# The down product of the experts: plain float32 operands in place of split float32r parts

## The edit

The transposed hidden rows are copied once, by ScalarE, as float32 into `hidT`. The down product is four float32 matmuls of 128 columns with the weights `wd` as they were loaded. The split weights `wds` with their four casts (VectorE) and four subtractions (GpSimd), the lower rows `hl`, and the addition `outx` are gone, with their semaphores.

```diff
@@ -103,7 +103,6 @@
         wguh = sb("wguh", [P, G, 2 * EF], F32R)
         wgul = sb("wgul", [P, G, 2 * EF], F32R)
         wd = sb("wd", [P, G, NC, D])
-        wds = sb("wds", [P, G, NC, 2, D], F32R)
 
         xin = [sb(f"xin{r}", [P, NT, D]) for r in range(R1)]
         xres = [sb(f"xres{r}", [P, NT, D]) for r in range(R1)]
@@ -188,9 +187,7 @@
         silu_first = sb("silu_first", [P, 1])
         act_g = [sb(f"act_g{r}", [P, EF]) for r in range(2)]
         hid = [sb(f"hid{r}", [P, EF]) for r in range(2)]
-        hh = [sb(f"hh{r}", [P, EF], F32R) for r in range(2)]
-        hl = [sb(f"hl{r}", [P, EF], F32R) for r in range(2)]
-        outx = sb("outx", [P, D])
+        hidT = [sb(f"hidT{r}", [P, EF]) for r in range(2)]
         outb = [sb(f"outb{r}", [P, D]) for r in range(R2)]
 
         bank = [ctx.enter_context(nc.psum_tensor(f"bank{i}", [P, 512], F32)) for i in range(8)]
@@ -275,10 +272,8 @@
         silu_done = sem("silu_done")
         h_done = sem("h_done")
         hT_ready = sem("hT_ready")
-        hh_done = sem("hh_done")
-        hl_done = sem("hl_done")
+        hT_done = sem("hT_done")
         y_ready = sem("y_ready")
-        out_part = sem("out_part")
         out_done = sem("out_done")
         out_sent = [sem(f"out_sent{r}") for r in range(R2)]
 
@@ -480,11 +475,8 @@
                                    allow_small_or_imprecise_dtypes=True).then_inc(slots_numbered, 1)
 
             def lower_weights(g):
-                pool.wait_ge(wh_done, 2 * g + 1)
+                pool.wait_ge(wh_done, g + 1)
                 nc.gpsimd.tensor_tensor(wgul[:, g, :], wgu[:, g, :], wguh[:, g, :].bitcast(F32),
-                                        ALU.subtract).then_inc(wl_done, 1)
-                pool.wait_ge(wh_done, 2 * g + 2)
-                nc.gpsimd.tensor_tensor(wds[:, g, :, 1, :], wd[:, g, :, :], wds[:, g, :, 0, :].bitcast(F32),
                                         ALU.subtract).then_inc(wl_done, 1)
 
             attention_steps(step)
@@ -642,7 +634,7 @@
                     act.wait_ge(hT_ready, n.count(1, 1))
                     if n.has(2):
                         act.wait_ge(y_ready, (n - 2).count(1, 1))
-                    nc.scalar.activation(hh[n.buf % 2][:, :], ps_ht[:, :], ACT.Copy).then_inc(hh_done, 1)
+                    nc.scalar.activation(hidT[n.buf % 2][:, :], ps_ht[:, :], ACT.Copy).then_inc(hT_done, 1)
 
             def tail(s):
                 if s == 1:
@@ -846,7 +838,6 @@
             def upper_weights(g):
                 dve.wait_ge(e_in[g], 16 * 3)
                 nc.vector.tensor_copy(wguh[:, g, :], wgu[:, g, :]).then_inc(wh_done, 1)
-                nc.vector.tensor_copy(wds[:, g, :, 0, :], wd[:, g, :, :]).then_inc(wh_done, 1)
 
 
 
@@ -1107,11 +1098,6 @@
                     dve.wait_ge(yh_done, n.count(1, 1))
                     nc.vector.tensor_tensor(yl[n.buf % 2][:, :], ps_y[:, 0:P], yh[n.buf % 2][:, :].bitcast(F32),
                                             ALU.subtract).then_inc(yl_done, 1)
-                if slot_live(s, 1):
-                    n = s - 1
-                    dve.wait_ge(hh_done, n.count(1, 1))
-                    nc.vector.tensor_tensor(hl[n.buf % 2][:, :], ps_ht[:, :], hh[n.buf % 2][:, :].bitcast(F32),
-                                            ALU.subtract).then_inc(hl_done, 1)
                 if slot_live(s, 0):
                     dve.wait_ge(silu_done, s.count(1, 1))
                     dve.wait_ge(u_ready, s.count(1, 1))
@@ -1127,9 +1113,7 @@
                     dve.wait_ge(y_ready, n.count(1, 1))
                     if n.has(R2):
                         dve.wait_ge(out_sent[n.buf], (n - R2).round * 16 + 16)
-                    nc.vector.tensor_tensor(outx[:, :], ps_out[:, D:2 * D], rowin[n.buf][:, 0:D], ALU.add).then_inc(out_part, 1)
-                    dve.wait_ge(out_part, n.count(1, 1))
-                    nc.vector.tensor_tensor(outb[n.buf][:, :], ps_out[:, 0:D], outx[:, :], ALU.add).then_inc(out_done, 1)
+                    nc.vector.tensor_tensor(outb[n.buf][:, :], ps_out[:, 0:D], rowin[n.buf][:, 0:D], ALU.add).then_inc(out_done, 1)
 
             expert_steps(dve, step2, tail)
 
@@ -1312,7 +1296,7 @@
             transpose_x2(Turn(R1, 0, B - 1))
             positions(Turn(R1, 0, B - 2))
 
-            pe.wait_ge(wl_done, 2 * G)
+            pe.wait_ge(wl_done, G)
             pe.wait_ge(first_table, FIRST_TABLE)
             pe.wait_ge(s_masked, B * NT)
             pe.wait_ge(x2T_done, B)
@@ -1347,7 +1331,7 @@
                     here = isinstance(s.trip, int), s.off - 2
                     gd = loaded[here] if here in loaded else group_of(s - 2)
                 if slot_live(s, 2):
-                    pe.wait_ge(hl_done, (s - 2).count(1, 1))
+                    pe.wait_ge(hT_done, (s - 2).count(1, 1))
                 if slot_live(s, 1):
                     n = s - 1
                     pe.wait_ge(h_done, n.count(EPG, EPG))
@@ -1369,13 +1353,9 @@
 
 
                     for c in range(NC):
-                        hi, lo = hh[n.buf % 2][:, c * P:(c + 1) * P], hl[n.buf % 2][:, c * P:(c + 1) * P]
-                        wdc = wds[:, bass.ds(gd, 1), c, :, :].rearrange("p g v d -> p (g v) d")
-                        if c == NC - 1:
-                            nc.tensor.matmul(ps_out[:, 0:D], lo, wdc[:, 0, :], start=False, stop=False)
-                        last = nc.tensor.matmul(ps_out[:, 0:2 * D], hi, wdc, start=c == 0, stop=c == NC - 1)
-                        if c < NC - 1:
-                            nc.tensor.matmul(ps_out[:, 0:D], lo, wdc[:, 0, :], start=False, stop=False)
+                        last = nc.tensor.matmul(ps_out[:, 0:D], hidT[n.buf % 2][:, c * P:(c + 1) * P],
+                                                wd[:, bass.ds(gd, 1), c, :].rearrange("p g d -> p (g d)"),
+                                                start=c == 0, stop=c == NC - 1)
                     last.then_inc(y_ready, 1)
 
             def tail(s):
```

## What the kernel has to compute

```python
def reference(x, W, macro_w, micro_w, gate_w, up_w, down_w):   # x is 16 x 512 x 128, float32
    x = x + attention(layernorm(x), W)
    # mixture of experts, 4 groups of 2 experts, model width 128, hidden width 256
    xf = layernorm(x).reshape(T, D)                # T = 8192 tokens
    macro_scores = sigmoid(xf @ macro_w)           # the best group of 4
    ...
    w = (macro_full[:, :, None] * micro_full).reshape(T, NUM_EXPERTS)
    gate = silu(einsum('td,edf->tef', xf, gate_w))
    up = einsum('td,edf->tef', xf, up_w)
    h = gate * up
    out = einsum('te,tef,efd->td', w, h, down_w)   # the down product
    return x + out.reshape(B, S, D)
```

## Baseline

| quantity | value |
|---|---|
| median of the timed runs | 409.37 us |
| the profiled execution: its time, its span | 411.65 us, 409.8 us |
| busy: TensorE, VectorE, ScalarE, GpSimd | 373.1, 312.7, 226.3, 251.5 us |
| down product, TensorE busy: `hh` x268, `hl` x201 + x67 | 73.0 us, 45.1 + 18.5 us |
| VectorE `hl` (128x512) x67, mean of one | 46.3 us, 691 ns |
| VectorE `outb` addition (128x128) x67, mean of one | 291 ns (median), `outx` likewise one of 0.28 us |
| idle time of TensorE from 200 to 400 us that a wait explains | 3.0 us |
| last down product starts, last addition starts | 397.58 us, 399.88 us |

### Its profile

The page is one execution under the profiler, slowest core; times in us unless marked ns, Lnnn a source line. Parts: engine busy times, 40 slices in busy tenths (PEclk is TensorE's granted clock), DMA queues, the critical chain, the costliest instruction groups (busy, mean ns, idle before and its releaser), DMA issues. The chain is left out here.

```text
span 409.8 us, 9280 instructions
## 1 busy us (share of the span) xinstructions
PE 373.1 (91%) x2315; PEld 294.5 (72%) x2315; DVE 312.7 (76%) x1400; ACT 226.3 (55%) x577; POOL 251.5 (61%) x305
## 2 busy tenths in 40 slices
PE   5679989999999999894999999999999999999980
PEld 4446657777777777673678888888878888888860
DVE  3298999999999988885498877777777777777750
ACT  3358778788887887652544444444445454544420
POOL 5179758888888887775735845454544545454430
PEclk9969999999999999995599999999999999999995
DMA  9902112222223110020101211111121111111100
GB/s 236 314 8 74 48 31 80 85 90 91 81 88 99 59 61 29 29 80 25 48 21 54 68 54 40 56 42 54 53 62 49 53 38 48 45 51 40 39 22 7
DMA packets 36897, 26.14 MB, mean 64 GB/s; under 512 B 4711, under 2 KB 34792, under 8 KB 36848
## 3 DMA queue, kind: packets, MB, share of 16 engines
q1 hardware_dynamic: 31840, 16.69, 15.1%
q0 software_dynamic: 4192, 8.66, 6.0%
q10 hardware_dynamic: 816, 0.20, 0.3%
HBM read 16.40 MB, written 9.33 MB: 63 GB/s over the span
## 5 line engine op out<-in xcount | busy, mean ns | idle before, releaser
L502 POOL DMA_INDIRECT out_dram<-outb,rowin x67 | 68.1, 1016 | 91.0 <-DVE outb L1132 86.9
L1113 DVE TENSOR_TENSOR hl<-bank,hh 128x512 fp32r<-128x512 f32 x67 | 46.3, 691 | 46.9 <-ACT hh L645 46.7
L1376 PE MATMUL bank<-wds,hh 128*128 x268 | 73.0, 324 | 1.1 <-DVE outb L1132 1.1
L433 POOL DMA_INDIRECT sorted_rows<-row,place x64 | 63.1, 986 | 17.4 <-issue 16.1
L1325 PE MATMUL bank<-wguh,yh 128*128 x134 | 65.5, 489 | 0.0
L634 ACT ACTIVATE yh<-bank 128x128 fp32r<-128x128 f32 x67 | 18.6, 278 | 74.8 <-PE bank L1338 74.8
L1121 DVE SCALAR_TENSOR_TENSOR hid<-act_g,rowin,bank 128x256 f32<-128x256 f32 x134 | 57.9, 473 | 2.1 <-PE bank L1327 2.0
L639 ACT ACTIVATE act_g<-bank 128x512 f32<-128x512 f32 x67 | 40.1, 598 | 30.7 <-PE bank L1327 30.7
L1327 PE MATMUL bank<-wguh,yl 128*128 x134 | 54.3, 405 | 0.0
L1376 PEld LDWEIGHTS bank<-wds,hh 128*128 128x128 f32 x268 | 51.0, 190 | 4.2 <-issue 1.2
L1326 PE MATMUL bank<-wgul,yh 128*128 x134 | 54.1, 404 | 0.0
(11 more groups left out here) (163 smaller groups left out, 854.1 us busy)
## 6 DMA issues: line engine op xcount, KB each, us to landing
rowin<-sorted_rows SPq DMA_DIRECT2D x67, 68.0 KB, 1.9
xin<-in_L_attn_x_dram SPq DMA_DIRECT2D x16, 256.0 KB, 2.9
xres<-in_L_attn_x_dram SPq DMA_DIRECT2D x16, 256.0 KB
out_dram<-outb,rowin POOLq DMA_INDIRECT x67, 2.4
wgu<-in_L_ffn_gate_w_dram SPq DMA_DIRECT2D x4, 256.0 KB, 6.2
wgu<-in_L_ffn_up_w_dram SPq DMA_DIRECT2D x4, 256.0 KB, 6.0
wd<-in_L_ffn_down_w_dram SPq DMA_DIRECT2D x4, 256.0 KB, 6.2
sorted_rows<-row,place POOLq DMA_INDIRECT x64
```

The costliest lines, as they stand in the source:

```text
L433: nc.gpsimd.indirect_dma_start(out=scratch, out_offset=bass.IndirectOffsetOnAxis(ap=place[n.buf][:, i:i + 1], axis=0), in_=row[n.buf][:, i ...
L502: nc.gpsimd.indirect_dma_start(out=out_d.rearrange("b s d -> (b s) d"), out_offset=bass.IndirectOffsetOnAxis(ap=rowin[s.buf][:, TOKEN:TOKE ...
L1113: nc.vector.tensor_tensor(hl[n.buf % 2][:, :], ps_ht[:, :], hh[n.buf % 2][:, :].bitcast(F32), ALU.subtract).then_inc(hl_done, 1)
L1376: last = nc.tensor.matmul(ps_out[:, 0:2 * D], hi, wdc, start=c == 0, stop=c == NC - 1)
```

## Timing with the edit

The edit saved 2.7% of the run time.

The changed kernel takes 397.80 us (median of 4 runs, 396.73 to 399.06) against 408.85 us before (4 runs, 408.24 to 410.43). The ratio is 0.9725, 95% interval 0.9683 to 0.9767: 11.05 us or 2.7% faster, where 411.2 us had been forecast.

The account below looks back on a forecast made before the run. The prediction took TensorE to bound the kernel where the down product lies. It summed 409.4 + 5 (down product) - 2 (start) - 1.2 (drain) = 411.2 us, range 408.0 to 413.8.

Parts of the forecast that it names:

- TensorE bounds the kernel, `hl` and its waits are off the path: Steady expert slots: TensorE busy all 40.00 us, VectorE 8 us to spare, so the 0.69 us `hl`, `outx` and waits cost nothing.
- The float32 down block takes 1.00 us like the attention's value product, +5 us over 67 slots: Down product: from 0.92 us to the value product's 1.00 us, adding 0.07 to 0.08 us a slot, about +5 us.
- The weight splitting at the start is worth 2 us: Start: without VectorE's casts (0.42 us each) and GpSimd's 1.28 us subtraction ahead of what TensorE awaits, -2 us.
- The drain gives 1.2 us: Drain of the last slots: nothing hides `hl` and `outx` there, so removing them gives about -1.2 us.
- If the block stays at 0.92 us, 406 us: Down block: better-hidden loads keep 0.92 us, leaving start and end gains and some short stalls; faster by over 0.5%: chance 0.15.

## Afterwards

### Why the prediction was wrong

The main cause of the gain: VectorE's `hl` (the 128 x 512 subtraction that makes the lower rows) was part of a loop over TensorE, ScalarE and VectorE that set the pace of the expert stage, and the change took it out. With `hl` alone put back into the changed kernel, unused, it took 404.3 us instead of 397.8, and the period from slot to slot rose from 2.84 to 2.91 us; with only half of its columns put back, too short to make the loop the longer one, it took 398.8 us, and the period stayed at 2.84 us. With `hl` alone taken from the kernel before, that took 405.3 us instead of 409.1. The rest is the weight splitting at the start (with it alone put back the changed kernel took 401.1 us), a slightly shorter down block, and a shorter drain.

- **"TensorE bounds the kernel, `hl` and its waits are off the path."** Wrong, and the step that hid the main gain: the sum had nothing for `hl` in the steady slots. It was read from TensorE being busy 40.00 us in 40 and VectorE 32. But one slot's transposes waited for `hid`, which stood behind the `hl` of the slot before, which stood behind ScalarE's copy of that slot's transposes. From start to start that is 0.68 us from the transposes to the copy, 0.63 to `hl`, 0.60 to the next slot's `hid` and 1.01 to its transposes, together 2.92 us a slot, while TensorE's own blocks add up to 2.87 (rows 0.03, gate 0.79, transposes of `hid` 0.36, up 0.78, down 0.92, rounded each, in the kernel before with `hl` taken out). TensorE and the loop were within 2% of each other, and an engine that is 80% busy sat in the longer one. The sign of it was in the trace before: of the 67 groups of `hid` transposes, 62 showed their weight loads idle for about 0.27 us on "issue", which is where the wait for `hid` hides (the line gives the total busy time, the mean of one in ns, and the idle time before them):

```profile
L1355 PEld LDWEIGHTS bank<-ident,hid 128*128 128x128 f32 x268 | 29.1, 142 | 19.1 <-issue 16.6
```

  In the profile after, the same group is idle for half of that, and almost none of it on "issue"; with all of `hl` put back it is 18.6 us on "issue" again:

```profile
L1339 PEld LDWEIGHTS bank<-ident,hid 128*128 128x128 f32 x268 | 33.5, 142 | 9.9 <-issue 1.3
```

- **"The float32 down block takes 1.00 us like the attention's value product, +5 us over 67 slots."** Wrong by its size and its sign: 0.88 to 0.89 us, against 0.92 before, so -2 us of TensorE's own work. These 7 us alone would have turned the forecast as well. The likeness held per instruction and not for the block. In both products the later instructions follow each other at about 0.11 us, in the down product (1.05 - 0.27) / 7 by the timeline. But the value product's first instruction took 0.38 us instead of 0.28, and the second came 0.21 us behind it: about 0.10 us of load lies open. In 15 of the 16 batches of before its first weight load starts 0.05 us after ScalarE has finished `zT`. In the down product `hidT` is long there, and the load runs 0.23 us ahead of its matmul, under the last product of up. The timeline of before (first two lines), then that of after, each with its weight loads:

```profile
126.78 0.30 PEld L1260 LDWEIGHTS bank<-wqkv,zT 128*128 128x128 f32 x2
126.78 0.38 PE L1260 MATMUL bank<-wqkv,zT 128*128 128x128 f32 x1
```

```profile
303.30 0.39 PE L1311 MATMUL bank<-wguh,yl 128*128 x1
303.31 0.53 PEld L1356 LDWEIGHTS bank<-wd,hidT 128*128 128x128 f32 x3
303.54 0.38 PE L1356 MATMUL bank<-wd,hidT 128*128 x2
```

  The Trainium skill, in TensorE: Matmul & The Clock Gate, section Step-by-step: what each phase is for, says that TensorE's queue pulls weight loads ahead of running matmuls; the trace agrees, the load at 303.31 stands ahead of the end of the up product. The late operand is not the whole reason in the attention, though. In the remaining batch `zT` was finished at 155.94, 0.7 us early, and the block still took 0.98 us: behind the short products of 12 columns its load came only 0.03 us ahead of its matmul. What a longer product in that place would have hidden was not tried.

```profile
156.64 0.30 PEld L1260 LDWEIGHTS bank<-wqkv,zT 128*128 128x128 f32 x2
156.67 0.36 PE L1260 MATMUL bank<-wqkv,zT 128*128 128x128 f32 x1
```

- **"The weight splitting at the start is worth 2 us."** Right in mechanism, over a third too small: 3.3 us by the medians with the splitting put back (whose runs spread over 3.9 us), 3.2 us by the two traces at the third batch, of which 2.4 us were left at the end of the profile with the splitting put back. The forecast took single durations; one of VectorE's four casts took 2.58 us there instead of 0.42, and stood ahead of the second batch's masks:

```profile
28.33 2.58 DVE L849 CAST wds<-wd 128x512 fp32r<-128x512 f32 x1
30.83 0.68 DVE L670 TENSOR_SCALAR zmask<-bank 128x512 f32<-128x512 f32 x1
```

- **"The drain gives 1.2 us."** Right in sign, half of the size: from the start of the last slot's row transposes to the end of the last addition it was 12.0 us before and 9.5 after. (The forecast's 1.2 us needs `outx` twice; `hl` and `outx` once each are 0.69 + 0.28 = 0.97 us.) Part of the 2.5 us is `hl` (10.6 us with it put back into the changed kernel), part the clock. Before, TensorE sat idle for 1.08 us ahead of the last down product, waiting for the second addition (`outb`) of the slot before, and the product ran at a granted clock of 0.53, close to the lower of the two levels (1.2 GHz), and took 1.93 us; after, it waited 0.58 us, ran at 1.00 and took 1.15 us. The profiled execution of before is 2.8 us above the median, and whether the others had the low clock there no trace shows. The windows of before and of after (the stretch; its length; busy us and instructions of PE, PEld, DVE, ACT and POOL; granted clock; DMA share; GB/s):

```profile
397.60:399.40 1.80, 1.80 (x8) 1.62 (x8) 0.00 (x0) 0.00 (x0) 0.98 (x1) 0.53 0.06 21
```

```profile
386.10:387.20 1.10, 1.08 (x8) 0.97 (x8) 0.00 (x0) 0.00 (x0) 0.53 (x1) 1.00 0.17 60
```

- **"If the block stays at 0.92 us, 406 us."** The way named for the other side pointed right: the loads do hide better than in the attention. But for what VectorE holds up it counted only some short stalls. The loop brings 0.055 to 0.08 us in every slot, and so this way stopped 8 us short.

In sum, the forecast had +5 - 2 - 1.2 = +1.8 us. The runs and traces give, in the medians' 11 us: 3.3 for the splitting, 6.5 for `hl` out of the loop once the block is the short one (first slots and its part of the drain included), and 1.3 for what is left. No run was made for that remainder; the second addition and the shorter block, as far as the loop let it show, are the candidates.

### What to carry to other kernels

Before an engine is taken as the limit because it is busy throughout, follow one slot's chain through all engines until it meets the next slot, and compare the sum of the hops with the period: here 2.92 us against a period of 2.93, with 2.87 us of work on the engine that looked full. An operation on an engine with slack that stands in such a loop costs only what makes the loop longer than the other limit: all of `hl` took up 0.60 us of the loop and cost 0.07 to 0.08 us a slot (6.5 us in all), half of it left the period as it was (1.0 us in all, within the scatter). When a block's price is taken from another place in the same kernel, take the spacing inside the block and look separately at whether its first weight load is hidden.

### What the runs showed that I had not expected

Four float32 products of 128 columns are no dearer on TensorE than four products of 256 columns and four of 128 in float32r: 0.88 against 0.92 us, both in eight instructions with eight weight loads. The float32 ones keep an even 0.11 us, while the float32r ones alternate between about 0.11 to 0.17 and 0.06 us. By the Trainium skill, FP8 and Floating Point Precision, section TensorE Precision Notes, true float32 takes four passes through the array; two instructions for each product are in the trace (x536 for 268 products), and what each instruction does inside no run here shows.

The two profiles also show that a cast of the same shape took from 0.42 to 2.58 us on VectorE during the start. What made it long was not tried. The one of 2.58 us ran while GpSimd subtracted 128 x 1024 values (28.15 to 30.63 us), but so did one of 0.42 us (at 21.14 us, GpSimd from 20.37 to 23.77), so that company alone does not explain it.
